# An LSTM on Trainium2: the order of two waits of VectorE ahead of the float32 h

## The chip, the cores and the metric

The kernel runs on all 8 NeuronCores of one Trainium2 chip. Each core computes 4 of the 32 batch rows, and no core talks to another. The time is device microseconds of the slowest core. Five engines work in parallel on a core, each from its own queue of instructions, and wait for each other by semaphores: TensorE (PE, matmuls; PEld is its weight load), VectorE (DVE), ScalarE (ACT), GpSimd (POOL) and SyncE (SP), which issues the DMAs.

## The reference

```python
def _L0_cond_ref(x, h0, Wx, Wh, b):
    N, T, D, H = (64, 128, 256, 256)
    Hdim = h0.shape[1]
    xW = jnp.einsum('ntd,dg->ntg', x, Wx) + b
    def step(carry, xw_t):
        prev_h, prev_c = carry
        a = xw_t + prev_h @ Wh
        i = jax.nn.sigmoid(a[:, :Hdim])
        f = jax.nn.sigmoid(a[:, Hdim:2 * Hdim])
        o = jax.nn.sigmoid(a[:, 2 * Hdim:3 * Hdim])
        g = jnp.tanh(a[:, 3 * Hdim:])
        next_c = f * prev_c + i * g
        next_h = o * jnp.tanh(next_c)
        return ((next_h, next_c), next_h)
    c0 = jnp.zeros_like(h0)
    _, hs = jax.lax.scan(step, (h0, c0), jnp.swapaxes(xW, 0, 1))
    return jnp.swapaxes(hs, 0, 1)
x = x + _L0_cond_ref(x, cond_1024, L0_cond_Wx, L0_cond_Wh, L0_cond_b)
```

x is (32, 256, 256) in float32: 32 rows, 256 time steps, 256 features; the state h has 256 features, and the gates 1024. The output is x plus the h of every step.

## The kernel before

A core cuts its 256 time steps into 16 segments of 16 places and runs all segments side by side: 16 segments x 4 rows = 64 columns. The state that a segment begins with isn't known at first, so the kernel sweeps over the places several times, each sweep starting from what the one before left at the end of the neighbouring segment. `MAIN` holds 56 steps, numbered by t: sweep 0 over places 8 to 15 (t = 0 to 7), sweep 1 over places 0 to 15 (t = 8 to 23), sweep 2 (t = 24 to 39) and sweep 3 (t = 40 to 55). Only the last sweep gives output. At the end the kernel compares the last two sweeps and would run a general path (`REST`) if they did not agree; in the profiled execution it is not run.

Features lie on the 128 partitions in two blocks, m = 0 and 1. One step does this: TensorE adds the recurrent products to the gates' input parts in PSUM (`recur`, line 618 in the profile, the matmul of `gates`), ScalarE makes `sig_if`, `tanh_g` and `sig_o` of them (lines 466, 468, 471), VectorE makes the products and the new c (`forget` line 797, `enter` line 802, `next_c` line 808), ScalarE makes `tanh_c` (line 475), and VectorE makes h.

Up to t = 19 the steps are coarse, and h is written once, as float16 (`fresh_h`, line 757). From t = 20 on they are exact. There VectorE makes the float32 h of both blocks (`full_h`, line 752) and then `delta`, the difference between h and `h_hat`, the float16 copy of h that an earlier sweep left for this place (`delta_h`, line 763). The recurrent product is split along with it: the large part, h_hat times both halves of the weights, doesn't depend on this step, and TensorE does it ahead of time in `inject`, with the gates' input parts (line 606); only the 16 matmuls of delta wait for VectorE.

ScalarE renews h_hat for the next sweep, one step later (`renew`, line 458, two waits in line 457 for the two blocks), in steps whose h is exact and whose sweep isn't the last; each renewal counts up the semaphore `s_hat`. `s.hat_needed` is the count that a step needs, the last renewal of its own place in an earlier sweep. It is 0 for every step up to t = 35, because the h_hat of those places was written by VectorE itself; from t = 36 (place 12 of sweep 2) to t = 55 it is above 0, and belongs to the step 16 numbers earlier.

In `run` on VectorE the order is written out by hand: `forget(0)`, `enter(0)`, `forget(1)`, `enter(1)`, `next_c(0)`, `next_c(1)`, and for an exact step the wait for `s_hat` if `hat_needed`, then `full_h(s, 0)`, `full_h(s, 1)`, `delta_h(s, 0)`, `delta_h(s, 1)`; after places 3, 7, 11 and 14 of the last sweep a reduction over the deltas (`largest_delta`, line 771). `full_h(s, m)` waits for tanh of c of its block in line 751. Other places with two waits ahead of one instruction are `forget` (sig_if in line 795, c in line 796), `next_c` at the first step of the last sweep (`c_before` and then the products, line 807) and GpSimd's addition of x (lines 379 and 380). The last step, t = 55, leaves the loop after `next_c`, and `full_h(end, 0)` and `full_h(end, 1)` stand in the comparison after it.

Of the kernel before, what the change touches and what calls it, by code (L numbers as in the profile page):

```python
# [138 lines left out]
def tiles_done(t, full):  # L139

    return [tile for tile, kind, k in (products_of(t - 1) if t > 0 else [])
            if TILES[tile][2] == full and k == BLOCKS - 1 and kind == ("cross" if full else "hi")]
# [18 lines left out]
def lstm_residual(nc, x, h0, Wx, Wh, bias, eye, out):  # L161
    ctx = ExitStack()
    with ctx:
# [3 lines left out]
        def sem(name):  # L167
            return ctx.enter_context(nc.semaphore(name))
# [98 lines left out]
        s_hat = sem("h_hat_renewed")  # L267
# [13 lines left out]
        def own(tile, m):  # L281

            return tile[:, m, ROWS:ROWS + COLS]
# [31 lines left out]
        def places(half):  # L315
            return slice(half * HALF, (half + 1) * HALF)
# [399 lines left out]
        def _(dve):  # L716
# [3 lines left out]
            def copy_coarse(tile, part):  # L720
                r = TILES[tile][1]
                dve.wait_ge(s_coarse_tile, NUMBER[tile])
                to, projection = coarse_copy(tile, part)
                nc.vector.tensor_scalar(to, projection, bias_sb[:, r:r + 1], None, ALU.add).then_inc(s_coarse["dve"], 1)  # L724

            def rest_x(half, k):

                dve.wait_ge(s_xhi[half][k], 1)
                nc.vector.tensor_tensor(x_lo[:, k, places(half)], x_sb[:, places(half), k], x_hi[:, k, places(half)].bitcast(F32),  # L729
                                        ALU.subtract).then_inc(s_xlo[half], 1)  # L730

            def rest_wh(piece):

                k, part = divmod(piece, WLO_PIECES // BLOCKS)
                regions = slice(part * BLOCKS, (part + 1) * BLOCKS)
                dve.wait_ge(s_whi["dve"], BLOCKS)
                dve.wait_ge(s_whi["act"], 1)
                nc.vector.scalar_tensor_tensor(wh_lo[:, k, regions], wh_raw[:, k, regions], w_scale[:, 0:1], wh_hi[:, k, regions],
                                               ALU.mult, ALU.subtract).then_inc(s_wlo, 1)

            def rest_tile(tile):

                half, r, full = TILES[tile]
                dve.wait_ge(s_xwhi, NUMBER[tile])
                nc.vector.scalar_tensor_tensor(xw_lo[:, places(half), r], tile_psum(tile), bias_sb[:, r:r + 1],
                                               xw_hi[:, places(half), r].bitcast(F32), ALU.add, ALU.subtract).then_inc(s_xwlo, 1)


            def full_h(s, m):

                dve.wait_ge(s_tanh_c[m], s.t + 1)
                nc.vector.tensor_tensor(h_f32[s.sweep % 2][:, s.place, m], sig_o[:, m], tanh_c[:, m], ALU.mult).then_inc(s_h[m], 1)  # L752

            def fresh_h(s, m):

                dve.wait_ge(s_tanh_c[m], s.t + 1)
                nc.vector.scalar_tensor_tensor(own(h_hat[:, s.place], m), sig_o[:, m], H_SCALE, tanh_c[:, m],  # L757
                                               ALU.mult, ALU.mult).then_inc(s_hi[m], 1)

            def delta_h(s, m):  # L760

                dve.wait_ge(s_h[m], s.h_count)
                nc.vector.scalar_tensor_tensor(own(delta[:, s.place], m), h_f32[s.sweep % 2][:, s.place, m], H_SCALE,  # L763
                                               own(h_hat[:, s.place], m), ALU.mult, ALU.subtract).then_inc(s_hi[m], 1)

            def largest_delta(s):

                chunk = s.place // DELTA_CHUNK
                for m in range(BLOCKS):
                    dve.wait_ge(s_hi[m], s.t + 1)  # L770
                nc.vector.tensor_reduce(delta_max[:, chunk:chunk + 1],
                                        delta[:, chunk * DELTA_CHUNK:s.place + 1].rearrange("p l m c -> p (l m c)"),
                                        AX_X, ALU.max, apply_absolute_value=True).then_inc(s_delta_max, 1)

            def high_h(s, m):

                dve.wait_ge(s_tanh_c[m], s.t + 1)
                nc.vector.scalar_tensor_tensor(own(h_hi, m), sig_o[:, m], H_SCALE, tanh_c[:, m], ALU.mult, ALU.mult).then_inc(s_hi[m], 1)

            def low_h(s, m):  # L780

                dve.wait_ge(s_h[m], s.h_count)
                dve.wait_ge(s_hi[m], s.t + 1)
                nc.vector.scalar_tensor_tensor(own(h_lo, m), h_f32[s.sweep % 2][:, s.place, m], H_SCALE, own(h_hi, m),
                                               ALU.mult, ALU.subtract).then_inc(s_lo[m], 1)

            def run(steps):
                for s in steps:
                    t = s.t
                    state = slice(0, COLS) if s.opens else slice(ROWS, ROWS + COLS)  # L790
                    I, F = range(2)

                    def forget(m):

                        dve.wait_ge(s_sig_if[m], t + 1)
                        dve.wait_ge(s_c[m], t)
                        nc.vector.tensor_tensor(prod[:, m, F], sig_if[:, m, F], c[:, m, state], ALU.mult).then_inc(s_prod[m], 1)  # L797

                    def enter(m):

                        dve.wait_ge(s_tanh_g[m], t + 1)
                        nc.vector.tensor_tensor(prod[:, m, I], sig_if[:, m, I], tanh_g[:, m], ALU.mult).then_inc(s_prod[m], 1)  # L802

                    def next_c(m):
                        if s.sweep == LAST_SWEEP and s.opens:
                            dve.wait_ge(s_before, m + 1)
                        dve.wait_ge(s_prod[m], 2 * t)
                        nc.vector.tensor_tensor(own(c, m), prod[:, m, I], prod[:, m, F], ALU.add).then_inc(s_c[m], 1)  # L808

                    forget(0)  # L810
                    enter(0)
                    forget(1)
                    enter(1)
                    next_c(0)
                    next_c(1)
                    if s is MAIN[-1]:
                        break
                    if s.kind == GENERAL_STEP:
                        high_h(s, 0)
                        high_h(s, 1)  # L820
                        full_h(s, 0)
                        full_h(s, 1)
                        low_h(s, 0)
                        low_h(s, 1)
                        continue
                    if s.fresh:
                        fresh_h(s, 0)
                        fresh_h(s, 1)
                    else:
                        if s.hat_needed:  # L830
                            dve.wait_ge(s_hat, s.hat_needed)
                        full_h(s, 0)
                        full_h(s, 1)
                        delta_h(s, 0)
                        delta_h(s, 1)
                    if s.last and (s.place % DELTA_CHUNK == DELTA_CHUNK - 1 or s.place == SEG_LEN - 2):
                        largest_delta(s)
                    if t == 1:
                        copy_coarse(7, REST_OF_HALF)
                        dve.wait_ge(s_x[0], 16)  # L840
                        nc.vector.tensor_copy(x_hi[:, 0, places(0)], x_sb[:, places(0), 0]).then_inc(s_xhi[0][0], 1)  # L841
                    if t == 2:
                        copy_coarse(4, REST_OF_HALF)
                        rest_x(0, 0)
                    if t == 3:
                        rest_x(0, 1)
                    if WLO_AT <= t < WLO_AT + WLO_PIECES:
                        rest_wh(t - WLO_AT)
                    for tile in tiles_done(t, full=False):
                        if (tile, WHOLE) in COPIES["dve"]:  # L850
                            copy_coarse(tile, WHOLE)
                    for tile in tiles_done(t - 1, full=True):
                        rest_tile(tile)

            end = MAIN[-1]
            with general_path(dve, "dve"):
                dve.wait_ge(s_y, SEG_LEN)
                for m in range(BLOCKS):
                    high_h(end, m)
                    low_h(end, m)  # L860
                run(REST)
# [56 lines left out]
            fresh_h(MAIN[0], 1)  # L918

            run(MAIN[1:])  # L920


# [70 lines left out]
```

## Time and profile before

| | before |
|---|---|
| median of 3 runs | 166.16 us (165.61 to 166.59) |
| the profiled execution | 166.26 us, slowest core's span 164.5 us |
| spans of the 8 cores | 161.9 to 164.5 us |
| PE busy | 150.1 us |
| DVE busy | 114.0 us |
| ACT busy | 93.6 us |
| POOL busy | 17.5 us |

The profile is of core 6, the slowest. "Busy" is the time that an engine spent in its instructions; the ends of matmuls are modelled. An instruction that only waits for a semaphore (EVENT_SEMAPHORE) isn't counted as busy, and is shown under a name with a q: DVEq is VectorE's queue. "Idle before" is the time in which the engine did nothing before an instruction, with the instruction that released it; "issue" stands where no such instruction is seen.

### The profile page before, as it was taken

The numbers are of one execution on the slowest core, as the hardware profiler recorded it, in microseconds if no ns is written. First come the engines' busy times: TensorE is split into PE (matmuls) and PEld (weight loads), VectorE is DVE, ScalarE is ACT, GpSimd is POOL, SyncE is SP. The second block draws the span as 40 slices with busy tenths as digits, with TensorE's granted clock in tenths as the row PEclk, the third lists the DMA queues.
The fourth block names the chain that finished last, engine by engine and source line by source line (L and its number), as shares of the span: only waits on it lengthen the run. The fifth ranks groups of instructions, "written<-read, shape, count | busy, mean of one in ns | idle before, by whom it ended". The sixth has DMA issues, their size and how long they took to land.

```text
span 164.5 us, 6536 instructions; the slowest of 8 cores (161.9 to 164.5 us)
## 1 busy us (share of the span) xinstructions
PE 150.1 (91%) x2558; PEld 126.0 (77%) x2558; DVE 114.0 (69%) x585; ACT 93.6 (57%) x448; POOL 17.5 (11%) x35
## 2 busy tenths in 40 slices
PE   6269978899999999999999999999999999999970
PEld 2025546567778777798999999999999899999960
DVE  1139579998998977776855766666566676857775
ACT  3030868778778767756556666575565454454450
POOL 5055140000000000000000000000002112112111
PEclk9999999999999999999999999999999999999998
DMA  3998000000000000000000000000000010100110
GB/s 60 181 291 248 19 4 4 0 4 0 0 4 2 4 0 0 6 4 0 6 4 0 4 4 0 6 6 4 0 4 6 2 68 4 68 2 4 70 48 16
DMA packets 2485, 4.75 MB, mean 29 GB/s; under 512 B 528, under 2 KB 1040, under 8 KB 2448
## 3 DMA queue, kind: packets, MB, share of 16 engines
q1 hardware_dynamic: 2448, 4.27, 9.5%
q8 instruction: 22, 0.36, 1.0%
q14 instruction: 15, 0.12, 0.3%
HBM read 3.22 MB, written 1.05 MB: 26 GB/s over the span
## 4 chain that ended last, share of the span: by engine, by line
PE 82%; DVE 9%; issue 5%; ACT 2%; DVEq 0%
PE psum L618 38%; PE psum L606 20%; PE psum L537 17%; PE psum L530 6%; DVE xw_coarse L724 2%; DVE prod L802 1%; DVE prod L797 1%; PE psum L561 1%; ACT sig_if L466 1%; ACT tanh_c L475 1%; DVE x_lo L729 1%; DVE c L808 1%; DVE h_hat L757 1%; DVE h_f L752 0%; DVE ones L717 0%
## 5 line engine op out<-in xcount | busy, mean ns | idle before, releaser
L618 PE MATMUL psum<-h_hat,wh_hi 128*128 128x64 f16 x880 | 56.1, 193 | 0.9 <-DVE h_hat L757 0.9
L466 ACT ACTIVATE sig_if<-psum 128x128 f32<-128x128 f32 x110 | 30.9, 281 | 35.3 <-PE psum L618 35.1
L618 PE MATMUL psum<-h_hat,wh_lo 128*128 128x64 f16 x576 | 42.4, 192 | 0.0
L618 PEld LDWEIGHTS psum<-h_hat,wh_hi 128*128 128x128 f16 x880 | 40.6, 97 | 2.3 <-DVE h_hat L757 1.7
L797 DVE TENSOR_TENSOR prod<-sig_if,c 128x64 f32<-128x64 f32 x110 | 24.5, 223 | 25.1 <-ACT sig_if L466 25.1
L606 PE MATMUL psum<-xw_hi,eye_scaled 128*128 128x192 f32 (+1 forms) x108 | 34.9, 324 | 0.7 <-ACT tanh_g L468 0.7
L475 ACT ACTIVATE tanh_c<-c 128x64 f32<-128x64 f32 x110 | 22.2, 248 | 17.1 <-DVE c L808 17.1
L618 PEld LDWEIGHTS psum<-h_hat,wh_lo 128*128 128x128 f16 x576 | 31.0, 97 | 0.0
L606 PE MATMUL psum<-xw_lo,eye_scaled 128*128 128x192 f32 (+1 forms) x108 | 29.4, 273 | 0.0
L468 ACT ACTIVATE tanh_g<-psum 128x64 f32<-128x64 f32 x110 | 25.5, 232 | 0.0
L618 PE MATMUL psum<-delta,wh_hi 128*128 128x64 f16 x560 | 23.9, 193 | 0.3 <-DVE delta L763 0.2
L802 DVE TENSOR_TENSOR prod<-sig_if,tanh_g 128x64 f32<-128x64 f32 x110 | 23.9, 217 | 0.0
L618 PEld LDWEIGHTS psum<-delta,wh_hi 128*128 128x128 f16 x560 | 19.8, 97 | 2.9 <-DVE delta L763 0.7
L606 PEld LDWEIGHTS psum<-xw_hi,eye_scaled 128*128 128x128 f32 x108 | 20.5, 190 | 1.0 <-ACT tanh_g L468 0.6
L537 PE MATMUL psum<-x_hi,wx_hi 128*128 128x512 f32 x64 | 20.6, 422 | 0.3 <-DVE x_hi L841 0.3
L606 PEld LDWEIGHTS psum<-xw_lo,eye_scaled 128*128 128x128 f32 x108 | 20.7, 192 | 0.0
L808 DVE TENSOR_TENSOR c<-prod 128x64 f32<-128x64 f32 x110 | 19.4, 217 | 0.0
L530 PE MATMUL psum<-ones 128*128 128x512 bf16 x42 | 13.4, 479 | 6.1 <-issue 4.4
L752 DVE TENSOR_TENSOR h_f<-sig_o,tanh_c 128x64 f32<-128x64 f32 x72 | 13.2, 223 | 8.0 <-ACT tanh_c L475 7.8
L471 ACT ACTIVATE sig_o<-psum 128x128 f32<-128x128 f32 x55 | 17.2, 312 | 0.0
L530 PEld LDWEIGHTS psum<-ones 128*128 128x128 bf16 x42 | 4.5, 117 | 13.4 <-issue 9.4
L763 DVE SCALAR_TENSOR_TENSOR delta<-h_f,h_hat 128x64 f16<-128x64 f32 x70 | 12.4, 218 | 0.0
(83 smaller groups left out, 163.2 us busy)
## 6 DMA issues: line engine op xcount, KB each, us to landing
wx_raw<-Wx SPq DMA_DIRECT2D x2, 512.0 KB, 8.2
x_sb<-x SPq DMA_DIRECT2D x2, 512.0 KB, 9.0
wh_raw<-Wh SPq DMA_DIRECT2D x4, 256.0 KB, 8.1
y<-y_sb SPq DMA_DIRECT2D x3, 256.0 KB, 2.5
y<-y_sb SPq DMA_DIRECT2D x1, 128.0 KB, 1.9
y<-y_sb SPq DMA_DIRECT2D x2, 64.0 KB, 1.7
eye_sb<-eye SPq DMA_DIRECT2D x1, 64.0 KB, 7.6
bias_sb<-bias SPq DMA_DIRECT2D x1, 4.0 KB, 8.1
```

The costliest lines, as they stand in the source:

```text
L466: nc.scalar.activation(sig_if[:, m].rearrange("p f c -> p (f c)"), gate_psum(s, m)[:, 0:2 * COLS], ACT.Sigmoid, scale=unscale).then_inc(s_ ...
L468: nc.scalar.activation(tanh_g[:, m], gate_psum(s, m)[:, 2 * COLS:3 * COLS], ACT.Tanh, scale=unscale).then_inc(s_tanh_g[m], 1)
L471: nc.scalar.activation(sig_o[:].rearrange("p m c -> p (m c)"), gate_psum(s, BLOCKS)[:, 0:2 * COLS], ACT.Sigmoid, scale=unscale).then_inc(s ...
L475: nc.scalar.activation(tanh_c[:, m], own(c, m), ACT.Tanh).then_inc(s_tanh_c[m], 1)
L530: nc.tensor.matmul(psum[:, 0], ones[:, 0:P], ones[:, :], start=True, stop=True, skip_group_check=True)
L537: return nc.tensor.matmul(to, weights[:, k, r], inputs[:, k, places(half)], start=start, stop=False, skip_group_check=True)
L606: nc.tensor.matmul(gate_psum(s, bank)[:, 0:len(regions) * COLS], eye_part[:, :], part[:, s.place, regions[0]:regions[-1] + 1].rearrange("p ...
L618: done = nc.tensor.matmul(gate_psum(s, bank)[:, at * COLS:(at + 1) * COLS], weights[:, k, r], state[:, k, first:first + COLS], start=False ...
L752: nc.vector.tensor_tensor(h_f32[s.sweep % 2][:, s.place, m], sig_o[:, m], tanh_c[:, m], ALU.mult).then_inc(s_h[m], 1)
L797: nc.vector.tensor_tensor(prod[:, m, F], sig_if[:, m, F], c[:, m, state], ALU.mult).then_inc(s_prod[m], 1)
L802: nc.vector.tensor_tensor(prod[:, m, I], sig_if[:, m, I], tanh_g[:, m], ALU.mult).then_inc(s_prod[m], 1)
L808: nc.vector.tensor_tensor(own(c, m), prod[:, m, I], prod[:, m, F], ALU.add).then_inc(s_c[m], 1)
```

## The change

The wait of VectorE for `s_hat` leaves `run`, where it stood ahead of `full_h(s, 0)`, and goes into `full_h`, for m = 0 alone, behind the wait for tanh of c. The semaphores, their counts and the arithmetic stay. `full_h(end, 0)`, after the last step, had no such wait and now has one.

```diff
             def full_h(s, m):
 
                 dve.wait_ge(s_tanh_c[m], s.t + 1)
+                if m == 0 and s.hat_needed:
+                    dve.wait_ge(s_hat, s.hat_needed)
                 nc.vector.tensor_tensor(h_f32[s.sweep % 2][:, s.place, m], sig_o[:, m], tanh_c[:, m], ALU.mult).then_inc(s_h[m], 1)
...
                     else:
-                        if s.hat_needed:
-                            dve.wait_ge(s_hat, s.hat_needed)
                         full_h(s, 0)
                         full_h(s, 1)
                         delta_h(s, 0)
```

## Rows read from the trace of the kernel before

**Rows 1.** The page of core 6: busy time, the chain, and h_hat's matmuls.
```profile
PE 150.1 (91%) x2558; PEld 126.0 (77%) x2558; DVE 114.0 (69%) x585; ACT 93.6 (57%) x448; POOL 17.5 (11%) x35
...
PE 82%; DVE 9%; issue 5%; ACT 2%; DVEq 0%
...
L618 PE MATMUL psum<-h_hat,wh_hi 128*128 128x64 f16 x880 | 56.1, 193 | 0.9 <-DVE h_hat L757 0.9
```

**Rows 2.** Stretches: from:to, us, busy us by engine (instructions), clock, DMA.
```profile
84.25:113.15 28.90, 28.90 (x653) 28.18 (x649) 18.65 (x120) 17.40 (x98) 0.00 (x0) 1.00 0.01 3
113.15:158.00 44.85, 44.51 (x977) 42.32 (x973) 29.84 (x183) 23.57 (x132) 6.76 (x16) 1.00 0.07 24
```

**Rows 3.** Timeline of TensorE, steps 24 and 37: start us, us, instructions merged.
```profile
84.62 0.22 PE L618 MATMUL psum<-h_hat,wh_lo 128*128 128x64 f16 x2
84.77 0.60 PE L618 MATMUL psum<-delta,wh_hi 128*128 128x64 f16 x13
...
116.01 0.22 PE L618 MATMUL psum<-h_hat,wh_lo 128*128 128x64 f16 x2
116.22 0.69 PE L618 MATMUL psum<-delta,wh_hi 128*128 128x64 f16 x16
```

**Rows 4.** Timeline of VectorE, steps 24 and 35 (in brackets: idle before, releaser).
```profile
84.20 0.37 DVE L752 TENSOR_TENSOR h_f<-sig_o,tanh_c 128x64 f32<-128x64 f32 x2 [0.19 <-ACT tanh_c L475]
84.49 0.35 DVE L763 SCALAR_TENSOR_TENSOR delta<-h_f,h_hat 128x64 f16<-128x64 f32 x2
...
110.71 0.37 DVE L752 TENSOR_TENSOR h_f<-sig_o,tanh_c 128x64 f32<-128x64 f32 x2 [0.18 <-ACT tanh_c L475]
```

**Rows 5.** The same view, steps 36 and 37.
```profile
113.19 0.36 DVE L752 TENSOR_TENSOR h_f<-sig_o,tanh_c 128x64 f32<-128x64 f32 x2 [0.26 <-ACT tanh_c L475]
...
115.66 0.36 DVE L752 TENSOR_TENSOR h_f<-sig_o,tanh_c 128x64 f32<-128x64 f32 x2 [0.26 <-ACT tanh_c L475]
115.94 0.35 DVE L763 SCALAR_TENSOR_TENSOR delta<-h_f,h_hat 128x64 f16<-128x64 f32 x2
```

**Rows 6.** Line 751's own instructions: count, ns min/median/max, first and last start.
```profile
L751 DVEq EVENT_SEMAPHORE  x19: 21/21/21, 113.1 to 158.0; - x19
```

**Rows 7.** The chain of waits, step 43: start us, us, what.
```profile
129.27 0.02 issue
129.29 0.15 DVE prod L797
...
130.11 0.27 ACT tanh_c L475
130.37 0.03 issue
130.40 0.02 DVEq L751
130.42 0.04 issue
130.47 0.23 DVE h_f L752
130.69 0.16 issue
```

**Rows 8.** Other waits that stand alone, lines 796 and 380.
```profile
L796 DVEq EVENT_SEMAPHORE  x110: 21/21/21, 21.7 to 159.5; - x110
...
L380 POOLq EVENT_SEMAPHORE  x16: 17/17/17, 123.5 to 161.2; - x16
```

**Rows 9.** Timeline of VectorE: the pair of c in steps 40 and 42.
```profile
122.46 0.41 DVE L808 TENSOR_TENSOR c<-prod 128x64 f32<-128x64 f32 x2
...
127.39 0.35 DVE L808 TENSOR_TENSOR c<-prod 128x64 f32<-128x64 f32 x2
```

**Rows 10.** Timeline of VectorE: the second h_f of step 43, and step 44.
```profile
130.85 0.23 DVE L752 TENSOR_TENSOR h_f<-sig_o,tanh_c 128x64 f32<-128x64 f32 x1 [0.16 <-issue]
...
133.25 0.36 DVE L752 TENSOR_TENSOR h_f<-sig_o,tanh_c 128x64 f32<-128x64 f32 x2 [0.26 <-ACT tanh_c L475]
```

## The prediction

> **What bounds the kernel now.** The page comes first. TensorE is busy 91% of the span, VectorE 69%, and the chain that ended last gives PE 82% and DVE 9% [rows 1]. Read alone, that says that VectorE's waits are free. Two stretches then: from 84.25 us (step 24) to 113.15 us run steps 24 to 35, from there to 158.00 us run steps 36 to 53; in both, TensorE is fully busy at a granted clock of 1.00 [rows 2]. The reader is to see next that "busy" hides a wait. Ends of matmuls are modelled: each of the 880 h_hat matmuls carries 193 ns on average [rows 1], yet a pair of them fills 0.22 us, so its second begins 0.03 us behind its first when nothing holds it [rows 3]. So I go by starts. In step 24 the last two h_hat matmuls of inject begin at 84.62 and 84.65 us and the first delta matmul at 84.77; in step 37 they begin at 116.01 and 116.04, the delta matmul at 116.22 [rows 3]. TensorE stands ready 0.12 us before the delta matmul in one and 0.18 us in the other, where 0.03 is its free cadence. And VectorE's first delta ends at 84.49 + 0.22 = 84.71 and 115.94 + 0.22 = 116.16 [rows 4, 5], each 0.06 us before its matmul. Delta releases TensorE in both kinds of step, so the loop delta, matmuls, sigmoid, products, c, tanh, h_f, delta sets the period, and TensorE has 0.09 us to spare per step even in the shorter one.
>
> **The two kinds of step.** VectorE's first h_f starts at 84.20 us in step 24 and at 110.71 in step 35: 11 steps, 2.41 us each; VectorE idles 0.19 us before h_f [rows 4]. From step 36 on, starts stand at 113.19 and 115.66: 2.47 us, with 0.26 us idle [rows 5]. The loops are written alike; what differs is that from place 12 of sweep 2 on `s.hat_needed` is not zero, so VectorE has two waits ahead of its first h_f. The profile shows the cost: a separate EVENT_SEMAPHORE on the DVE queue at line 751, the tanh wait, exactly 19 times, from 113.1 to 158.0 us [rows 6]. These are steps 36 to 54. The chain of waits at step 43 lays it open: tanh_c ends 130.11 + 0.27, 0.03 us later that queue instruction runs 0.02, then come 0.04 us of issue before h_f [rows 7]. That is 0.09 to 0.10 us from tanh to h_f. A wait that rides on its instruction is passed in 0.02 to 0.03 us: the product at line 797 follows sig_if after 0.02 [rows 7].
>
> **Which wait rides.** Before, the h_hat wait is written first and the tanh wait second, and it is the second that stands alone. The same elsewhere: `forget` writes sig_if (line 795) and then c (line 796), and the c wait stands alone 110 times; GpSimd's second wait, line 380, stands alone 16 times [rows 8]. The first written rides, the later one goes ahead of it as an instruction of its own. After the change tanh is written first: it rides, and the h_hat wait stands alone.
>
> **The change, part by part.** (a) *The old wait for h_hat moves.* Its count belongs to a step 16 earlier (place 12 of sweep 1 for place 12 of sweep 2, and so on), some 40 us back, so it never holds anything; it is 0.02 us of the DVE queue. It now runs while VectorE idles 0.26 us before h_f, and the cover is proved by `forget`: the same form (late wait riding, old one alone ahead) leaves only 0.02 us after sig_if [rows 7]. Cost 0; were the cover gone, 0.02 + 0.04 per step. Behind it on VectorE stand two h_f and two delta, none of which can start before tanh anyway. (b) *The tanh wait rides.* Idle before h_f falls from 0.26 to 0.19, so 0.07 per step. The second h_f and the deltas follow 0.28 us behind the first h_f in steps of the slow kind (113.19 or 115.66 to delta, 115.94), 0.29 in the fast kind (84.20 to 84.49) [rows 4, 5], because there tanh of the second block is just late. Net 0.06, which is the difference of the periods, 2.47 - 2.41. What is late next is that second tanh, and after it TensorE with its 0.09 us. In 18 of the 19 steps: 18 x 0.06 = 1.08 us. (c) *Step 40* gains almost nothing: there a pair of c takes 0.41 us instead of 0.35 [rows 9], for the wait on `c_before` also makes an own instruction (line 807), so tanh of the second block comes late and holds the second h_f. I take 0.01 (bounds 0 and 0.06). (d) *Step 43.* The second h_f starts at 130.85, 0.38 us behind the first (130.47), where others stand 0.14 apart; 0.16 of idle is put down to issue [rows 7, 10], that is to no semaphore. Up to step 44 (133.25) it takes 2.78 us instead of 2.47 [rows 10], 0.31 more: 0.38 - 0.14 = 0.24 is the stall, and I leave the other 0.07 to the delta reduction of line 771 that follows in this step. It is a late instruction in the DVE queue: before, that queue stands in the tanh wait until 130.42, and I read the stall as beginning there; it then lasts until about 130.82, 0.40 us. With tanh riding, the queue can run on from the second c, which ends at 130.47 - 0.26 = 130.21 and, some 0.2 us long, begins about 130.0. The second h_f is then there at 130.4, while tanh of the second block comes at about 130.38 + 0.15 = 130.5. So I take a gain of 0.24, bounds 0 and 0.25. (e) *The last step* gets a wait that it didn't have, for `full_h(end, 0)` now has it too. VectorE is working on the comparison before it, so 0; bound 0.06. ScalarE, GpSimd, SP and all DMAs issue what they issued.
>
> Sum: 1.08 + 0.01 + 0.24 = 1.33 us. The profiled execution took 166.26 us (span 164.5 and 1.8 around it), so 164.93; it stands 0.10 above the median of 166.16, from which the forecast is 164.83, say **164.85 us**. Bounds by the terms alone: 1.07 (d at nothing) to 1.4.
>
> The Trainium skill (Perfetto Trace Analysis, Identifying the Most-Contended Engine) says to work on the engine with the highest occupancy first. By that rule TensorE at 91% would swallow the whole saving and the time would stay 166.16; the same section warns that matmul occupancy doesn't measure headroom, and the 0.12 and 0.18 us between starts bear the warning out. The skill's Advanced Engine Details (Miscellaneous Facts) puts a sequencer's reading of a semaphore at 50 to 100 ns; an estimate by that page for 19 waits is 0.95 to 1.9 us, beside the rows' 0.07 each.
>
> **Rivals.**
> 1. *The waits gain, step 43's stall stays* (the late instruction comes at its own time, or waits behind h_f in the queue). 166.16 - 1.09 = 165.1. For it: nothing in the trace shows such a stall being hidden; against: the queue has 0.4 us more of time. Chance 0.27.
> 2. *Nothing moves*, 166.2: TensorE bounds the steps after all, or the tanh wait stays alone whichever is written first. Against the first: the 0.06 between delta's end and its matmul in both kinds of step. Against the second: lines 796 and 380. Chance 0.12. A half gain, about 165.6, if the faster step meets another limit in the last sweep, where GpSimd and the stores work beside it (POOL 6.76 us in the second stretch, none in the first [rows 2]): 0.06.
> 3. *Slower*: with tanh written first, both waits stand alone and in the written order, so that the old h_hat wait is worked off after tanh has come. Each step then pays a second 0.02 + 0.04 of [rows 7] behind tanh, 19 x 0.06 = 1.1 us, 167.3. It decides as soon as h_f carries no tanh wait of its own. Against it: in steps 24 to 35 it does carry it. Chance 0.05.
>
> **How the numbers follow.** Forecast 0.50, rival 1 0.27, nothing 0.12, half 0.06, slower 0.05. A measurement of this kernel can tell about 0.5% (0.83 us) from no change. Forecast and rival 1 both lie beyond it, rival 1 by only 0.26 us, so with the spread of the runs (165.61 to 166.59) I count 0.70 of their 0.77 as faster, and a little of the half gain; same 0.22, slower 0.06. Range: 164.85 less half a microsecond of spread gives 164.3; upward it takes in rival 1 with its spread and the half gain, 165.8.
>
> **What would show it.** Line 751 no longer stands alone, and a separate wait in its place carries the h_hat semaphore and runs before tanh ends; VectorE idles 0.19 before h_f in steps 36 to 54; steps are 2.41 us apart (up to 2.48 with a reduction); the delta matmul starts 0.12, not 0.18, behind the last h_hat matmul; no issue gap at step 43. It is wrong if the idle time stays at 0.26, or if it falls and the period stays at 2.47, for then TensorE bounds the step; or if a new stall of the queue appears elsewhere.

## The result, and the profile after

| | before | after |
|---|---|---|
| median of 20 runs each | 166.27 us | 165.06 us |
| ratio, with its 95% interval | | 0.993 (0.9908 to 0.9952) |
| the profiled execution | 166.26 us | 164.88 us |
| its slowest core's span | 164.5 us (core 6) | 163.1 us (core 7) |
| first h_f of step 24 to first h_f of step 54 | 73.84 us | 72.49 us |

The changed kernel is faster by 0.7%, with an interval of 0.5 to 0.9%, or by 0.8 to 1.5 us. Three disturbed executions of before, of 175.8 to 177.0 us, are left out of the ratio, and without them its median is 166.19 us. The traces agree with each other much better than the times: from the first h_f of step 24 to that of step 54 the eight cores take 73.81 to 73.93 us before and 72.47 to 72.53 after. First the line of before at step 54, on which the 73.84 of the table rests (158.04 - 84.20 [rows 4]).

```profile
158.04 0.36 DVE L752 TENSOR_TENSOR h_f<-sig_o,tanh_c 128x64 f32<-128x64 f32 x2 [0.26 <-ACT tanh_c L475]
```

The page of after, core 7: busy time by engine and the chain.

```profile
PE 149.7 (92%) x2558; PEld 126.1 (77%) x2558; DVE 114.1 (70%) x585; ACT 93.6 (57%) x448; POOL 17.5 (11%) x35
...
PE 84%; DVE 8%; issue 5%; ACT 2%; DVEq 0%
```

Beside [rows 1], nothing but the shares has moved: each engine does the same work in a shorter span. The next view is that of the stretches (from:to, us, busy by engine, clock, DMA), cut near steps 24, 36 and 54.

```profile
84.27:113.18 28.91, 28.91 (x653) 28.21 (x649) 18.69 (x121) 17.42 (x98) 0.00 (x0) 1.00 0.01 3
113.18:156.66 43.48, 43.48 (x976) 42.20 (x973) 29.93 (x183) 23.47 (x132) 6.76 (x16) 1.00 0.07 25
```

Together the two stretches take 72.39 us, where they took 73.75 [rows 2], at the same granted clock of 1.00. Singly they can't be set beside [rows 2], for the middle cut stands 0.05 us behind the h_f of step 36 here and 0.04 ahead of it there. From h_f to h_f the comparison is clean. Steps 24 to 36 take 28.91 us after (84.22 to 113.13) and 28.99 before (84.20 to 113.19), the 0.08 being mostly the shorter wait ahead of step 36's own h_f; steps 36 to 54 take 43.58 (to 156.71) instead of 44.85 (to 158.04). So the difference lies where the diff has its effect. Timeline of VectorE after, steps 20 and 21, 24, 36 and 37, the pair of c of step 40, then 43, 44 and 54 (in brackets: idle before, releaser).

```profile
72.70 0.37 DVE L754 TENSOR_TENSOR h_f<-sig_o,tanh_c 128x64 f32<-128x64 f32 x2 [0.18 <-ACT tanh_c L475]
...
76.24 0.37 DVE L754 TENSOR_TENSOR h_f<-sig_o,tanh_c 128x64 f32<-128x64 f32 x2 [0.18 <-ACT tanh_c L475]
...
84.22 0.37 DVE L754 TENSOR_TENSOR h_f<-sig_o,tanh_c 128x64 f32<-128x64 f32 x2 [0.19 <-ACT tanh_c L475]
...
113.13 0.37 DVE L754 TENSOR_TENSOR h_f<-sig_o,tanh_c 128x64 f32<-128x64 f32 x2 [0.18 <-ACT tanh_c L475]
...
115.54 0.37 DVE L754 TENSOR_TENSOR h_f<-sig_o,tanh_c 128x64 f32<-128x64 f32 x2 [0.19 <-ACT tanh_c L475]
...
122.23 0.41 DVE L810 TENSOR_TENSOR c<-prod 128x64 f32<-128x64 f32 x2
...
129.37 0.22 DVE L804 TENSOR_TENSOR prod<-sig_if,tanh_g 128x64 f32<-128x64 f32 x1
129.51 0.35 DVE L810 TENSOR_TENSOR c<-prod 128x64 f32<-128x64 f32 x2
130.05 0.37 DVE L754 TENSOR_TENSOR h_f<-sig_o,tanh_c 128x64 f32<-128x64 f32 x2 [0.19 <-ACT tanh_c L475]
130.34 0.35 DVE L765 SCALAR_TENSOR_TENSOR delta<-h_f,h_hat 128x64 f16<-128x64 f32 x2
130.80 0.72 DVE L773 TENSOR_REDUCE delta_max<-delta 128x1 f32<-128x544 f16 x1
...
132.51 0.37 DVE L754 TENSOR_TENSOR h_f<-sig_o,tanh_c 128x64 f32<-128x64 f32 x2 [0.18 <-ACT tanh_c L475]
...
156.71 0.37 DVE L754 TENSOR_TENSOR h_f<-sig_o,tanh_c 128x64 f32<-128x64 f32 x2 [0.18 <-ACT tanh_c L475]
```

The reader is to see three things. The idle time before h_f is 0.18 to 0.19 us in steps 36 and up, as in [rows 4] and no longer the 0.26 of [rows 5]. The starts stand 2.41 us apart (113.13, 115.54) where they stood 2.47. And in step 43 the two h_f come as one pair: the gap that [rows 7, 10] put down to issue is gone, and step 44 follows 2.46 us later, not 2.78. The separate wait is still there, but at another time. First the row of line 753 (the wait for h_hat; count, ns, first and last start), then TensorE at step 37.

```profile
L753 DVEq EVENT_SEMAPHORE  x20: 21/21/21, 112.7 to 159.4; - x20
```

```profile
115.96 0.22 PE L618 MATMUL psum<-h_hat,wh_lo 128*128 128x64 f16 x2
116.11 0.66 PE L618 MATMUL psum<-delta,wh_hi 128*128 128x64 f16 x15
```

Twenty in place of the 19 of [rows 6], since the last step has one now. The first is worked off at 112.7 us, 0.4 before h_f starts at 113.13, while VectorE still makes c; the tanh wait stood in the queue at 113.1. TensorE's second h_hat matmul of the last pair begins at 115.96 + 0.03 = 115.99 and delta's at 116.11: it stands ready for 0.12 us, where it stood ready for 0.18 [rows 3]. It is still the one that waits.

### The profile page after: what moved, and what is told of

It reads as the page before. It is cut to its first block, busy times and chain, and to the rows that moved or that the text cites. A ratio compares the mean times of both kernels' runs of the same rounds, so it can differ in the third digit from the quotient of the medians.

```text
span 163.1 us, 6537 instructions; the slowest of 8 cores (160.6 to 163.1 us)
## 1 busy us (share of the span) xinstructions
PE 149.7 (92%) x2558; PEld 126.1 (77%) x2558; DVE 114.1 (70%) x585; ACT 93.6 (57%) x448; POOL 17.5 (11%) x35
## 4 chain that ended last, share of the span: by engine, by line
PE 84%; DVE 8%; issue 5%; ACT 2%; DVEq 0%
PE psum L618 38%; PE psum L606 20%; PE psum L537 17%; PE psum L530 7%; DVE xw_coarse L724 2%; PE psum L561 1%; DVE prod L804 1%; DVE prod L799 1%; ACT sig_if L466 1%; ACT tanh_c L475 1%; DVE x_lo L729 1%; DVE c L810 1%; DVE h_hat L759 1%; DVE ones L717 0%; DVE all_agree L944 0%
## 5 line engine op out<-in xcount | busy, mean ns | idle before, releaser
L530 PE MATMUL psum<-ones 128*128 128x512 bf16 x42 | 14.1, 498 | 5.4 <-issue 3.8
(83 smaller groups left out, 163.1 us busy)
```

The lines of the kernel that those rows point to most:

```text
L530: nc.tensor.matmul(psum[:, 0], ones[:, 0:P], ones[:, :], start=True, stop=True, skip_group_check=True)
```

## The experiments

All kernels were run beside the kernel before on the same chips. "Slow kind" and "fast kind" are steps of 2.47 and 2.41 us.

### The old wait taken out

```diff
             def full_h(s, m):
 
                 dve.wait_ge(s_tanh_c[m], s.t + 1)
-                if m == 0 and s.hat_needed:
-                    dve.wait_ge(s_hat, s.hat_needed)
```

(on the changed kernel)

> The changed kernel without VectorE's wait for h_hat, so that the first h_f carries the tanh wait and nothing stands alone ahead of it. Nothing of the computation is left out: ScalarE renews h_hat 16 steps earlier, before the tanh that h_f waits for. Theory (the old wait costs nothing once it stands ahead of a riding tanh wait): idle before h_f 0.19 us, steps 2.41 us apart, the time of the changed kernel, 165.1 us, within 0.2. Rival (the wait still costs its 0.02 to 0.06 us per step in the queue): 19 x 0.02 to 0.06 = 0.4 to 1.1 us faster than the changed kernel, 164.0 to 164.7.

Measured: 165.0 us, ratio to before 0.9924 (0.9896 to 0.9952); the changed kernel, run again on its own chip (last experiment), has 0.9932 (0.9905 to 0.9958). The timeline of VectorE, steps 36 and 37 of core 6:

```profile
112.10 0.37 DVE L752 TENSOR_TENSOR h_f<-sig_o,tanh_c 128x64 f32<-128x64 f32 x2 [0.19 <-ACT tanh_c L475]
...
114.51 0.37 DVE L752 TENSOR_TENSOR h_f<-sig_o,tanh_c 128x64 f32<-128x64 f32 x2 [0.19 <-ACT tanh_c L475]
```

With no such wait in the queue at all, idle time (0.19) and step (2.41) are those of the changed kernel. So the h_hat wait ahead of a riding tanh wait costs nothing that the trace can show, and the theory stands: the change has got everything that there was to get from this wait.

### An old wait put behind tanh

```diff
             def full_h(s, m):
 
+                if m == 0 and s.hat_needed and s is not MAIN[-1]:
+                    dve.wait_ge(s_zero, 5)
                 dve.wait_ge(s_tanh_c[m], s.t + 1)
+                if m == 0 and s.hat_needed and s is not MAIN[-1]:
+                    dve.wait_ge(s_eye_in, 16)
```

(on the kernel before, whose h_hat wait comes first in `run` and rides)

> The kernel before with two more waits long since satisfied (states zeroed, eye loaded), which share one queue instruction that stands behind the tanh wait and ahead of h_f, in steps 36 to 54. This is the queue as rival 3 had it. Theory (a queue instruction behind tanh is paid in full, since TensorE waits for delta in these steps): 19 x 0.02 (its own time) to 0.07 (what the first one cost) = 0.4 to 1.3 us slower than before, 166.6 to 167.6; steps 2.49 to 2.54 us apart, and the gap between TensorE's last h_hat matmul and its first delta matmul grows by as much. Rival (TensorE bounds the steps, or a second queue instruction costs nothing behind a first): 166.3, steps 2.47 apart. Where step 43's stall lands with 8 more instructions ahead of it is open, plus or minus 0.25 us.

Measured: 167.99 us, ratio 1.0113 (1.0066 to 1.0159). Three views of it, core 4: VectorE's steps 36, 37 and 54, TensorE at step 37, and the chain at step 51 (start us, us, what).

```profile
113.16 0.36 DVE L756 TENSOR_TENSOR h_f<-sig_o,tanh_c 128x64 f32<-128x64 f32 x2 [0.35 <-ACT tanh_c L475]
...
115.73 0.36 DVE L756 TENSOR_TENSOR h_f<-sig_o,tanh_c 128x64 f32<-128x64 f32 x2 [0.35 <-ACT tanh_c L475]
...
159.90 0.36 DVE L756 TENSOR_TENSOR h_f<-sig_o,tanh_c 128x64 f32<-128x64 f32 x2 [0.35 <-ACT tanh_c L475]
```

```profile
115.98 0.22 PE L618 MATMUL psum<-h_hat,wh_lo 128*128 128x64 f16 x2
116.28 0.69 PE L618 MATMUL psum<-delta,wh_hi 128*128 128x64 f16 x16
```

```profile
151.34 0.27 ACT tanh_c L475
151.61 0.03 issue
151.64 0.02 DVEq L753
151.66 0.05 issue
151.70 0.05 DVEq L755
151.75 0.04 issue
...
152.47 0.02 DVEq L774
152.49 0.40 issue
152.88 0.06 DVE delta_max L775
```

The step grows from 2.47 to 2.57 us, VectorE's idle time from 0.26 to 0.35, and TensorE stands ready for 116.28 - 116.01 = 0.27 us in place of 0.18: all three by 0.09 to 0.10. A second queue instruction behind tanh is thus paid in full, and paid again by TensorE, whose matmuls haven't changed; TensorE doesn't bound these steps. The price was expected too low (0.02 to 0.07 per step): the chain shows 0.05 for the instruction, which carries both added waits, and 0.04 of issue behind it. Its own row says the same 19 times (count, ns min/median/max):

```profile
L755 DVEq EVENT_SEMAPHORE  x19: 49/50/50, 113.1 to 159.8; - x19
```

Of the two waits that share it, one was written ahead of tanh and is worked off behind it all the same. "The first written rides, the later one stands alone" is thus shown for two waits on one instruction; with four the order in the queue isn't the written one.

From step 36 to step 54 this kernel takes 159.90 - 113.16 = 46.74 us; before took 158.04 - 113.19 = 44.85 [rows 5]. 18 x 0.10 = 1.8 of the 1.89 are the waits. The rest fits the stall of step 43, which isn't there (0.25 less), and another one at step 51 (some 0.35 more): 0.40 us of issue stand ahead of the reduction there, where an instruction behind a wait that stands alone has 0.04 to 0.05 otherwise.

### The slow kind brought into steps 20 to 35

```diff
             def full_h(s, m):
 
+                if m == 0 and s.kind != GENERAL_STEP and not s.hat_needed:
+                    dve.wait_ge(s_zero, 5)
                 dve.wait_ge(s_tanh_c[m], s.t + 1)
```

(on the changed kernel)

> The changed kernel with an old wait (states zeroed) written ahead of tanh in steps 20 to 35 alone, so that there the tanh wait stands alone as it did before in steps 36 to 54. Theory: steps 24 to 35 go from 2.41 to 2.47 us, 12 x 0.06 = 0.7 us slower than the changed kernel, 165.8; steps 20 to 23, in which TensorE begins delta's matmuls only 0.34 us or more after delta is there, don't change at all. Rival (the 0.06 belongs to something else in steps 36 to 54, such as GpSimd's or the stores' work): 165.1. A count of 16 steps in place of 12, 1.0 us, would say that TensorE's lead doesn't count either.

Measured: 166.14 us, ratio to before 0.9997 (0.9971 to 1.0022), some 1.1 us above the changed kernel, not 0.7. Timeline of VectorE, core 2: steps 20 and 21; 24 and 25; step 32; step 36; step 51.

```profile
72.69 0.36 DVE L756 TENSOR_TENSOR h_f<-sig_o,tanh_c 128x64 f32<-128x64 f32 x2 [0.26 <-ACT tanh_c L475]
...
76.23 0.36 DVE L756 TENSOR_TENSOR h_f<-sig_o,tanh_c 128x64 f32<-128x64 f32 x2 [0.26 <-ACT tanh_c L475]
...
84.22 0.36 DVE L756 TENSOR_TENSOR h_f<-sig_o,tanh_c 128x64 f32<-128x64 f32 x2 [0.26 <-ACT tanh_c L475]
...
86.69 0.36 DVE L756 TENSOR_TENSOR h_f<-sig_o,tanh_c 128x64 f32<-128x64 f32 x2 [0.26 <-ACT tanh_c L475]
...
103.98 0.36 DVE L756 TENSOR_TENSOR h_f<-sig_o,tanh_c 128x64 f32<-128x64 f32 x2 [0.26 <-ACT tanh_c L475]
104.41 0.36 DVE L767 SCALAR_TENSOR_TENSOR delta<-h_f,h_hat 128x64 f16<-128x64 f32 x2
...
113.96 0.37 DVE L756 TENSOR_TENSOR h_f<-sig_o,tanh_c 128x64 f32<-128x64 f32 x2 [0.19 <-ACT tanh_c L475]
...
151.39 0.72 DVE L775 TENSOR_REDUCE delta_max<-delta 128x1 f32<-128x544 f16 x1 [0.46 <-DVE delta L767]
```

Three readings. Steps 24 and 25 stand 2.47 us apart: the slow kind is made by the place of the tanh wait and by nothing that belongs to the last sweeps, and from step 36 on the idle time is 0.19 again. Steps 20 and 21 stand 3.54 us apart, although VectorE idles 0.26 in both; in the changed kernel, where it idles 0.18 there, they stand 3.54 apart too (72.70 and 76.24). There TensorE has other matmuls to do first. In the changed kernel it takes up the delta of steps 20 to 23 only 0.34 us or more after it is ready, here 0.28 us or more: the 0.06 comes out of time that delta would have waited anyway. That is what rival 2 had claimed for all steps; it is true of four. The rest above 12 x 0.06 = 0.72 us is again the stall, twice: 0.43 us from h_f to delta in step 32 instead of 0.28, and 0.46 us idle ahead of the reduction of step 51 where the changed kernel's step 43 has 130.80 - (130.34 + 0.35) = 0.11. The surplus is 0.15 + 0.35 = 0.5 us, and 0.72 + 0.5 = 1.2; the trace has 73.71 us from step 24 to step 54, where the changed kernel has 72.49.

### Where the stall sits

```diff
             copy_coarse(6, FEW)
+            dve.wait_ge(s_zero, 5)
             fresh_h(MAIN[0], 0)
```

(on the kernel before: one more queue instruction ahead of the first step)

> The kernel before with one more instruction in VectorE's queue, an old wait of its own ahead of the first fresh h, long before step 20. It asks whether step 43's stall sits at a fixed place of the queue. Theory (fixed place, on which the second h_f of step 43 happens to stand): the stall moves to the first h_f of step 43, behind the tanh wait, which then starts 0.3 to 0.4 us late, and the second follows 0.14 us behind; step 43 takes 2.8 to 2.9 us. Rival (it belongs to that moment, such as a store or a transfer near it): second h_f still 0.38 us behind the first.

```diff
             copy_coarse(6, FEW)
+            dve.wait_ge(s_zero, 5)
             fresh_h(MAIN[0], 0)
+            dve.wait_ge(s_zero, 5)
             fresh_h(MAIN[0], 1)
```

(on the kernel before: two more)

> As the last one, the kernel before, with two more queue instructions of VectorE far ahead instead of one. The fixed place then falls on the tanh wait of step 43 itself, at a time when the queue has nothing else to do. Theory (a late instruction costs nothing where the queue has time): no stall in step 43, which takes 2.53 us as steps 47 and 51 do, not 2.78; 0.25 us less in steps 36 to 54 than before, with the old order of the waits. Rival (the stall is due to tanh's wait standing alone): 2.78 again.

The timeline of VectorE, steps 43 and 44, with one more instruction (core 4) and then with two (core 1):

```profile
130.82 0.36 DVE L752 TENSOR_TENSOR h_f<-sig_o,tanh_c 128x64 f32<-128x64 f32 x2 [0.61 <-ACT tanh_c L475]
...
133.35 0.36 DVE L752 TENSOR_TENSOR h_f<-sig_o,tanh_c 128x64 f32<-128x64 f32 x2 [0.26 <-ACT tanh_c L475]
```

```profile
129.98 0.36 DVE L752 TENSOR_TENSOR h_f<-sig_o,tanh_c 128x64 f32<-128x64 f32 x2 [0.26 <-ACT tanh_c L475]
...
132.50 0.36 DVE L752 TENSOR_TENSOR h_f<-sig_o,tanh_c 128x64 f32<-128x64 f32 x2 [0.26 <-ACT tanh_c L475]
```

With one more, the stall moves from the second h_f to the first, which now waits 0.61 us instead of 0.26; the pair itself is whole. The 0.35 is paid between steps 42 and 43, not in the step that was named in the expectation. With two more it falls on the tanh wait, and nothing is left of it: 2.52 us to step 44, all waits in the old order. This kernel's one run took 165.43 us, the one with one more 166.38; the median of before was 166.32 and 166.38 on the same two chips. A single run says little: of the 0.9 us the trace accounts for 0.28 (73.56 us from step 24 to step 54, before 73.84). The stall belongs to a place of the queue and not to a moment. Counted along the queue in the trace, the instruction that comes late is VectorE's 564th before and with one more, the 436th in step 32 and the 692nd in step 51 of the two kernels above: 128 apart each time. In the changed kernel the 564th is still the second h_f of step 43, and it comes 0.15 us behind the first: there the stall was hidden by the new order, and not by a shift of the count. The nearer the place to the late wait that stands alone, the more it costs: 0.35 us right behind it (one more; step 51), 0.25 one instruction further (before), 0.15 two further (step 32).

```diff
             copy_coarse(6, FEW)
+            dve.wait_ge(s_zero, 5)
+            dve.wait_ge(s_bias, 16)
+            dve.wait_ge(s_ones, 1)
             fresh_h(MAIN[0], 0)
+            dve.wait_ge(s_zero, 5)
+            dve.wait_ge(s_bias, 16)
+            dve.wait_ge(s_ones, 1)
             fresh_h(MAIN[0], 1)
```

(on the changed kernel: six waits, which make four more queue instructions)

> The changed kernel with four more queue instructions of VectorE far ahead. The fixed place then falls on the first c of step 43, in the middle of the products, where the queue is not ahead of the engine for long. Theory (the riding tanh wait hid the stall because it gave the queue time, and only at that place): a stall of 0.1 to 0.35 us comes back in step 43 ahead of c, although all waits are in the new order; the other steps stay at 2.41. Rival (the new order hides such a stall wherever it falls): step 43 stays at 2.46.

The timeline of VectorE, core 0, from the products of step 43 on:

```profile
128.60 0.22 DVE L804 TENSOR_TENSOR prod<-sig_if,tanh_g 128x64 f32<-128x64 f32 x1
128.79 0.36 DVE L810 TENSOR_TENSOR c<-prod 128x64 f32<-128x64 f32 x2
129.34 0.37 DVE L754 TENSOR_TENSOR h_f<-sig_o,tanh_c 128x64 f32<-128x64 f32 x2 [0.19 <-ACT tanh_c L475]
```

The c starts 0.19 us after the product, where it starts 0.14 after it in the changed kernel (129.37 to 129.51): 0.05 us is all that shows, less than was expected. From h_f of step 42 to that of step 43 it is 2.47 us instead of 2.41. Here c follows instructions whose late waits ride; all the stalls that cost more (0.15 to 0.35 us) follow a late wait that stands alone, at line 751 or its like or at the reduction's line 774. So the expected size was wrong: the stall is there in the new order too, but nearly all of it is hidden. That the queue runs ahead of the engine there and so has time to take it is the likely reading, and isn't shown by itself. This kernel's one run took 164.23 us, below every median here, and not by its waits: from step 24 to step 54 it takes 72.61 us against 72.49, and its slowest core reaches step 24 at 83.42 us instead of 84.22.

### The other waits of the same kind

```diff
-                        pool.wait_ge(s_h[0], s.h_count)
                         pool.wait_ge(s_h[1], s.h_count)
+                        pool.wait_ge(s_h[0], s.h_count)
...
-                for m in range(BLOCKS):
+                for m in reversed(range(BLOCKS)):
                     dve.wait_ge(s_hi[m], s.t + 1)
...
+                        dve.wait_ge(s_prod[m], 2 * t)
                         if s.sweep == LAST_SWEEP and s.opens:
                             dve.wait_ge(s_before, m + 1)
-                        dve.wait_ge(s_prod[m], 2 * t)
...
-            for m in range(BLOCKS):
+            for m in reversed(range(BLOCKS)):
                 dve.wait_ge(s_c[m], end.t + 1)
```

(on the changed kernel)

> The changed kernel with the same exchange at the four other places where the late wait stood alone: next_c of step 40 (products first, then c_before), largest_delta (second delta first), the comparison at the end (second c first) and GpSimd's addition of x (second h_f first). Theory: step 40 from 2.46 to 2.41, steps 43, 47 and 51 from 2.46 to about 2.42, the comparison 0.05 us earlier; 0.2 to 0.3 us in all, 164.8, which the times alone can hardly tell from the changed kernel, but the trace can. Rival (those steps are held by something else, such as the reduction's own 0.72 us): steps 43, 47 and 51 stay at 2.46.

> The changed kernel as it is, beside the one with the other waits exchanged, on the same chip: 165.1, 1.2 us below before.

Measured on one chip: 164.95 us, ratio 0.9909 (0.9879 to 0.994), and for the changed kernel alone 165.05 us, ratio 0.9932 (0.9905 to 0.9958). The intervals overlap, and the times don't tell the two apart. The trace does. The timeline of VectorE with the waits exchanged, core 6: steps 40 and 41, then 43 and 44.

```profile
122.59 0.37 DVE L754 TENSOR_TENSOR h_f<-sig_o,tanh_c 128x64 f32<-128x64 f32 x2 [0.19 <-ACT tanh_c L475]
...
125.00 0.37 DVE L754 TENSOR_TENSOR h_f<-sig_o,tanh_c 128x64 f32<-128x64 f32 x2 [0.19 <-ACT tanh_c L475]
...
129.82 0.37 DVE L754 TENSOR_TENSOR h_f<-sig_o,tanh_c 128x64 f32<-128x64 f32 x2 [0.18 <-ACT tanh_c L475]
130.11 0.36 DVE L765 SCALAR_TENSOR_TENSOR delta<-h_f,h_hat 128x64 f16<-128x64 f32 x2
130.50 0.72 DVE L773 TENSOR_REDUCE delta_max<-delta 128x1 f32<-128x544 f16 x1
...
132.24 0.37 DVE L754 TENSOR_TENSOR h_f<-sig_o,tanh_c 128x64 f32<-128x64 f32 x2 [0.19 <-ACT tanh_c L475]
```

Both steps take 2.41 to 2.42 us, with the reduction and with the `c_before` wait too; the reduction starts 0.03 us after the second delta, where it started 0.11 after it. From the first h_f of step 24 to that of step 54 the eight cores take 72.28 to 72.36 us, in the two traces of the changed kernel 72.47 to 72.55. From there to the end of the span it is 162.6 - 156.35 = 6.25 us against 163.1 - 156.71 = 6.39. Together that is about 0.35 us less than the changed kernel, in the traces; the times of the runs don't prove it.

## Why the prediction was right

- **Forecast 164.85, measured 165.06**, inside the range, and faster by more than 0.5% as the likeliest case had it. The profiled execution fell by 1.38 us, the stretch from step 24 to step 54 by 1.35, where the sum of the terms was 1.33. The medians (166.19 and 165.06) differ by 1.13, which the interval of the ratio (0.8 to 1.5 us) can't tell from it.
- **Which wait rides**: shown. After the change the h_hat wait stands alone, 20 times; exchanging the order at four more places moved their late wait onto its instruction too, and left the old one standing alone.
- **(a) the old wait is free**: shown by taking it out.
- **(b) 0.06 per step, TensorE not in the way**: shown from both sides, by steps of 2.41 where they were 2.47, by steps 24 to 35 brought to 2.47 by an old wait written ahead of tanh, and by steps of 2.57 with one more queue instruction. The delta matmul of step 37 begins 0.12 us behind the last h_hat matmul where it began 0.18 behind. Steps 20 to 23 show the limit: with TensorE 0.34 us late or more, the same 0.06 is worth nothing.
- **(c) step 40**: it gained 0.01 as expected (2.465 to 2.457 us). After the change a pair of c still takes 0.41 us there, and exchanging its own two waits is what brought it to 2.41. The one that stood alone is the wait for the products, written second in line 807; the wait on `c_before`, written first, rides.
- **(d) step 43's stall**: hidden, as taken, 0.25 us. Its length is confirmed too: with one more instruction h_f starts 0.40 us behind the tanh wait's own instruction. That the stall stands at a fixed place of the queue was not foreseen, and that a gain could be had from it here is luck: it is there because the place falls just behind a tanh wait. The kernel before gets the same 0.25 us from two idle instructions far ahead.
- **(e) the last step's new wait**: no cost seen; from step 54 to the end of the span it is 6.4 us in both kernels.
- **What missed** are side terms. The reduction's share of step 43, put at 0.07, is 0.05 (2.46 against 2.41), and the stall's is 0.25 or a little more instead of 0.24. The price of a queue instruction behind tanh was set at 0.02 + 0.04 in rival 3. The one that was run cost 0.10, but it carries two waits and takes 0.05 us itself; rival 3's would have carried one, as line 751's does, and no run has two such in a row. Last, the lower bound by the terms, 1.07, doesn't come out of them: with c and d at nothing and 0.06 lost in e it is 1.02.
- **The rule of the most-contended engine** (the Trainium skill, Perfetto Trace Analysis, Identifying the Most-Contended Engine) points at TensorE both by its matmuls (91%) and by its weight loads (77%), against VectorE's 69% [rows 1], and as the prediction read it the saving would have been swallowed; that failed here. The same section's warning, that matmul busy time is no good measure of headroom, held.

## What to carry to other kernels

Where one instruction waits for two semaphores, find out which of the two becomes a queue instruction of its own (in this kernel the one written last), and write the wait that comes late first, so that it rides: 0.06 us per step here, as long as the engine's result is what the next one waits for. Judge that by the starts of the matmuls around the hand-over, not by a busy share. And when a kernel's steps differ by a few tenths of a microsecond with "issue" beside them, shift the queue by an instruction or two and see whether the gap moves before you explain it by the work.

## What the runs showed of the hardware that was not expected

- VectorE's instructions number 436, 564 and 692, counted in the trace and 128 apart, come late where the queue has no time to spare. A stall costs 0.35 us right behind a late wait that stands alone, 0.05 us among riding waits, and nothing on such a wait itself. What causes it wasn't tried, and stays open.
- On VectorE's queue an instruction with two waits takes 49 to 50 ns where one with a single wait takes 21 ns, and 0.04 to 0.05 us of issue stand behind each.
